# A decoder layer with eight experts on one core: the last batches' routing set into the steps of the first ten tiles, and the closing sums moved to PE

## The edit

It does five things.

- The steps of the first part end at s = 31 on DVE, 32 on PE and POOL and 33 on ACT. What is left of the last six batches is written as pieces into the expert steps: a function `beside(i, place)` on each engine lists which piece stands at which place of which tile, tiles 0 to 9. Tile 0's rows are transposed in step 32 (`rows(0)`) and taken on DVE in step 31 (`take_rows(0)`). Two pieces get another bank (`late_o`).
- `EARLY` is 23 instead of 22, which gives 15 early tiles; the late tables are worked out in tiles 10 to 12, the gates' exponential in tile 11. `MIXED` is 8: `ps_y` has one bank until tile 8. The chunks' banks are now the same in all tiles.
- SP reads the table entries of a step at its head, before its waits.
- Last stage: ACT writes two diagonal matrices for each batch, `ident` scaled by the tokens' gates, three in each tile from tile 15 on (`diagonals`). PE sums the token and the two weighted results in PSUM with three products; DVE takes the statistics from there; ACT normalizes from there into `xall`; SP issues the stores, two batches each.
- Token rows of `expert_out` are ordered by the token's place in the batch first (row = 32 p + b), so that one load brings four batches with 2 KB runs; all loads (two of two batches, seven of four) are issued at once into a buffer for all.

```diff
-    EARLY = B - 10
+    EARLY = B - 9
...
+        LOADS = [(0, 2), (2, 2)] + [(t, 4) for t in range(4, B, 4)]
+        g12 = sb("g12", [P, 2, B, D])
...
+        diag = [call[:, :, :], xhat[:, :, 0:D]]
...
-        MIXED = 4
+        MIXED = 8
+        banks = [ps_s[:, 0], ps_s[:, 1]] + [ps_t[:, k, :].rearrange("p (a b) -> p a b", a=4) for k in (1, 0)]
...
         def ps_y(n):
-            return ps_t[:, 0 if n < MIXED else n % 2, 0:TILE]
+            return ps_m[:, 1 if n < MIXED else n % 2, 0:2, :].rearrange("p a b -> p (a b)")
...
+                    if has(i, -2):
+                        first = sp.value_load(srow[0:1, i + 2:i + 3], min_val=0, max_val=E * N - TILE)
+                    if has(i, -1):
+                        up_one = expert(i + 1)
+                    if has(i, 0):
+                        down_one = expert(i)
...
-                pool.iota(iota_i[:, 0:B], pattern=[[S, B]], base=N, channel_multiplier=1).then_inc(rcst, 1)
+                pool.iota(iota_i[:, 0:B], pattern=[[1, B]], base=N, channel_multiplier=B).then_inc(rcst, 1)
...
+                    if (i, c) == (0, 0): trans_f(B + 1); trans_c(B + 1)
+                    if (i, c) == (0, 1): gram_of(B + 1); logits(B + 1); vp(B + 1)
+                    if (i, c) == (0, 3): project(B + 1)
+                    if (i, c) == (1, 1): second_out(B + 1)
+                    if (i, c) == (1, 3): ranks(B + 1); second_sum(B + 1)
...
-                for s in range(first_step, last_step + 1):
+                for s in range(first_step, B + 1):
...
+                    if s == B: rows(0)
...
+                        pe.matmul(sum_bank(t), ident[:, :], xall[:, t, :], start=True, stop=False)
+                        pe.matmul(sum_bank(t), diag[0][:, t, :], g12[:, 0, t, :], start=False, stop=False)
+                        pe.matmul(sum_bank(t), diag[1][:, t, :], g12[:, 1, t, :], start=False, stop=True).then_inc(summed, 1)
...
+                    for m in range(3 * k, min(3 * k + 3, 2 * B)):
+                        done = act.activation(diag[m % 2][:, m // 2, :], ident[:, :], ACT.Copy,
+                                              scale=(gate1, gate2)[m % 2][:, m // 2:m // 2 + 1])
...
+                    if (i, place) == (0, 3): gram_exp(B - 2)
...
+                    if (i, place) == (3, 2): gram_exp(B - 1)
...
-                    if i == 8: gate_exp()
+                    if i == 11: gate_exp()
...
+                    if (i, place) == (2, 1): stats2(B - 2); aggr2(B - 2); own_rank(B - 5)
+                    if (i, place) == (2, 3): centred(B - 2); norm2(B - 2)
+                    if (i, place) == (2, 4): row_of(B - 5); shift4(B - 3)
...
+                    if s == B - 1: take_rows(0)
```

More of the change, by code:

```diff
@@ L460, in expert_step @@
                     par = i % 2
+                    beside(i, 0)
                     if has(i, -1):
@@ L612, in second_out @@
                     pe.wait_ge(vpT_ready, b + 1)
+                    if b >= B - 2:
+                        pe.wait_ge(logits_read, b - 2)
+                        pe.matmul(late_o, gA[:, :], vpT[:, :], start=True, stop=True).then_inc(o_done, 1)
+                        return
                     pe.matmul(m1b, gA[:, :], vpT[:, :], start=True, stop=True).then_inc(o_done, 1)
@@ L744, in p_down, with rows, beside @@
                     mm.then_inc(down, 1)
+                def rows(n):
+                    par = n % 2
+                    pe.wait_ge(s_in[par], 8 * (n - par) + 16)
+                    if n == 0:
+                        pe.wait_ge(pT_ready[2], B)
+                    elif n == 1:
+                        pe.wait_ge(attT_ready, B)
+                    else:
+                        pe.wait_ge(xg_ready, n)
+                    for a in range(2):
+                        mm = pe.transpose(ps_x(n)[:, a * P:(a + 1) * P], xst[:, par, a, 0:D], ident[:, :])
+                    mm.then_inc(s_trans, 1)
+                def beside(i, c):
+                    if (i, c) == (0, 0): trans_f(B + 1); trans_c(B + 1)
[3 more added lines that the diff above has]
+                    if (i, c) == (1, 3): ranks(B + 1); second_sum(B + 1)
+                    if (i, c) == (2, 0): trans_f(B + 2); trans_c(B + 2)
+                    if (i, c) == (2, 1): vp(B + 2)
+                    if (i, c) == (3, 0): gram_of(B + 2); logits(B + 2)
+                    if (i, c) == (4, 0): second_out(B + 2)
+                    if (i, c) == (4, 2): ranks(B + 2); second_sum(B + 2)
+                    if (i, c) == (5, 0): trans_f(B + 3)
+                    if (i, c) == (5, 2): logits(B + 3)
+                    if (i, c) == (6, 0): trans_f(B + 4)
+                    if (i, c) == (6, 1): ranks(B + 3)
+                    if (i, c) == (6, 3): logits(B + 4)
+                    if (i, c) == (7, 0): trans_f(B + 5)
+                    if (i, c) == (7, 2): ranks(B + 4)
+                    if (i, c) == (8, 0): logits(B + 5)
+                    if (i, c) == (8, 3): ranks(B + 5)
+                    if (i, c) == (9, 2): all_counts()
                 def expert_step(i):
@@ L941, in expert_step @@
                         silu(i - 1, 1)
+                    beside(i, 1)
                     if has(i, 0):
                         bias(i, 1, par)
+                        if i >= FULL:
+                            diagonals(i - FULL)
+                        beside(i, 2)
                         bias(i, 2, par)
                         silu(i, 0)
+                        beside(i, 3)
                         bias(i, 3, par)
-                for s in range(first_step, last_step + 1):
+                        beside(i, 4)
+                for s in range(first_step, B + 2):
                     if ever(s - 4): copy_vp(s - 4)
@@ L968, in _ @@
                     if s == -1: other_weights()
-                for i in range(last_step - B - 2, TILES + 1):
+                for i in range(TILES + 1):
                     expert_step(i)
                 for t in range(B):
-                    q = t % R
                     act.wait_ge(nm5_ready, t // 2 + 1)
-                    act.activation(fin[:, q, :], fin[:, q, :], ACT.Identity, bias=nm5[:, q:q + 1],
-                                   scale=rs5[:, q:q + 1]).then_inc(fin_ready, 1)
-                    act.wait_ge(fin_ready, t + 1)
-                    before(act, stored[t % Q], 16 * (t // Q))
-                    act.dma_start(out[t], fin[:, q, :]).then_inc(stored[t % Q], 16)
-                for q in range(Q):
-                    act.wait_ge(stored[q], 16 * (B // Q))
+                    act.wait_ge(summed, t + 1)
+                    act.activation(xall[:, t, :], sum_bank(t), ACT.Identity, bias=nm5[:, t:t + 1],
+                                   scale=rs5[:, t:t + 1]).then_inc(fin_ready, 1)
             @block.vector
@@ L1268, in sum_y, with take_rows @@
                                       ALU.min, ALU.max).then_inc(y_ready, 1)
+                def take_rows(n):
+                    par = n % 2
+                    dve.wait_ge(s_trans, n + 1)
+                    dve.wait_ge(p_in, n + 1)
+                    before(dve, up, CH * (n - 1))
+                    dve.tensor_scalar(xg[:, par, :], ps_x(n), prt[:, n % 3, 0:1], prt[:, n % 3, 1:2],
+                                      ALU.mult, ALU.add).then_inc(xg_ready, 1)
+                    before(dve, aimed, n)
+                    dve.tensor_scalar(mine[:, :], xst[:, par, :, D + 1], ecol[:, n:n + 1], -float(N),
+                                      ALU.is_equal, ALU.mult).then_inc(own, 1)
+                    dve.wait_ge(own, n + 1)
+                    dve.tensor_tensor(dest[:, n, :], mine[:, :], xst[:, par, :, D], ALU.add).then_inc(aimed, 1)
```

290 lines of the change are left out of this document (166 added, 124 removed).

## The computation

```python
x = _layernorm(x + attn(x))                # 16 heads, decayed scores, softmax over 128 keys
x = _layernorm(x + xattn(x, ctx_1024))     # attention over features, 16 groups of 8
xf = _layernorm(x, ln_g, ln_b)             # 4096 tokens
scores, idx = top_k(xf @ router_w, 2)      # 2 of 8 experts for each token
gate = softmax(scores)
out = sum over e: gates_e * _expert(xf, e) # LayerNorm, W1, W2 (128x512), silu, Wo (512x128)
x = _layernorm(x + out)
```

## The kernel as it stood

| | us |
|---|---|
| median of 3 executions | 659.1 |
| lowest, highest | 658.13, 659.37 |
| profiled execution, own time | 660.0 |
| its span, first to last instruction | 658.3 |
| PE busy | 571.1 (87%) |
| DVE busy | 517.6 (79%) |
| ACT busy | 413.3 (63%) |
| POOL busy | 396.9 (60%) |

### Its profile

The page is one execution under the profiler, slowest core; times in us unless marked ns, Lnnn a source line. Parts: engine busy times, 40 slices in busy tenths (PEclk is TensorE's granted clock), DMA queues, the critical chain, the costliest instruction groups (busy, mean ns, idle before and its releaser), DMA issues. The chain is left out here.

```text
span 658.3 us, 18037 instructions
## 1 busy us (share of the span) xinstructions
PE 571.1 (87%) x5083; PEld 448.8 (68%) x5083; DVE 517.6 (79%) x1572; ACT 413.3 (63%) x1111; POOL 396.9 (60%) x749
## 2 busy tenths in 40 slices
PE   3689999999999999999996789989999999999100
PEld 2256777777776776777674677878889889988100
DVE  1456898889899888888995366888888888887494
ACT  2366888888888888888784333464555555554044
POOL 2562558878878878878788546434444444444263
PEclk9998999999999999999998788999999999999655
DMA  3371212113131121211102334556665666664273
GB/s 96 125 99 34 67 37 76 49 51 86 41 84 54 40 85 50 75 55 50 39 14 78 114 96 148 171 144 187 189 182 180 192 185 178 187 190 137 83 214 103
DMA packets 75648, 70.19 MB, mean 107 GB/s; under 512 B 7808, under 2 KB 58560, under 8 KB 75552
## 3 DMA queue, kind: packets, MB, share of 16 engines
q1 hardware_dynamic: 64784, 55.18, 29.6%
q0 software_dynamic: 5392, 11.01, 5.2%
q10 hardware_dynamic: 5376, 2.85, 1.4%
HBM read 53.85 MB, written 15.17 MB: 105 GB/s over the span
## 5 line engine op out<-in xcount | busy, mean ns | idle before, releaser
L1005 DVE TENSOR_TENSOR sc<-ps_s,decay 128x512 f32<-128x512 f32 x128 | 84.9, 686 | 29.5 <-PE ps_s L670 29.2
L742 PEld LDWEIGHTS ps_t<-wot,hid 128*128 128x128 f32 x624 | 93.9, 194 | 15.9 <-DVE hid L1258 5.0
L483 POOL DMA_INDIRECT expert_out<-yt,dest x78 | 81.1, 1040 | 38.0 <-issue 28.2
L742 PE MATMUL ps_t<-wot,hid 128*128 128x128 f32 x624 | 96.5, 278 | 4.4 <-DVE hid L1258 2.0
L670 PE MATMUL ps_s<-kbd,qT 32*128 32x512 f32 x256 | 76.9, 678 | 10.4 <-DMA kbd<-key_image 5.8
L797 ACT ACTIVATE pT<-ps_t 128x512 f32<-128x512 f32 x128 | 72.7, 593 | 17.1 <-PE ps_t L681 17.1
L926 ACT ACTIVATE x2c<-ps_s,prt 128x256 f32<-128x256 f32 x78 | 36.9, 473 | 69.4 <-PE ps_s L724 58.0
L681 PEld LDWEIGHTS ps_t<-ident,sc 128*128 128x128 f32 x512 | 57.5, 144 | 32.6 <-issue 30.4
L1016 DVE TENSOR_REDUCE rowmax<-sc 128x8 f32<-128x1024 f32 x64 | 78.1, 1220 | 0.7 <-issue 0.3
L882 ACT ACTIVATE sc<-sc,rowmax 128x128 f32<-128x128 f32 x256 | 77.9, 391 | 0.0
L681 PE MATMUL ps_t<-ident,sc 128*128 128x128 f32 x512 | 77.5, 285 | 0.1
(11 more groups left out here) (231 smaller groups left out, 1396.2 us busy)
## 6 DMA issues: line engine op xcount, KB each, us to landing
w2t<-in_L_ffn_W_dram SPq DMA_DIRECT2D x39, 256.0 KB, 2.7
w1t<-in_L_ffn_W_dram SPq DMA_DIRECT2D x39, 256.0 KB, 2.9
wot<-in_L_ffn_Wo_dram SPq DMA_DIRECT2D x39, 256.0 KB, 3.4
kbd<-key_image SPq DMA_DIRECT2D x32, 256.0 KB
xst<-expert_in SPq DMA_DIRECT2D x39, 130.0 KB, 2.1
g<-expert_out SPq DMA_DIRECT2D x32, 128.0 KB, 2.6
key_image<-kT SPq DMA_DIRECT2D x32, 64.0 KB, 2.0
call<-in_ctx_dram SPq DMA_DIRECT2D x8, 256.0 KB, 6.8
```

The source lines that it names most:

```text
L483: pool.indirect_dma_start(ys_dram[:, :], bass.IndirectOffsetOnAxis(ap=dest[:, n, a:a + 1], axis=0), yt[:, par, a, :], None).then_inc(y_out ...
L742: mm = pe.matmul(ps_y(i)[:, a * P:(a + 1) * P], hid[:, par, c, a * P:(a + 1) * P], wot[:, par, c, :], start=(c == 0 and a == 0), stop=(c = ...
L1005: dve.tensor_tensor(sc[:, 2 * (b % 2) + i // 2, j:j + 4, :], ps_s[:, i % 2, :, :], decay[:, :].unsqueeze(1).to_broadcast([P, 4, S]), ALU.m ...
```

## Expected

PE was taken as never idle in attention and steady tiles, DVE as full in the last stage, with 35 us lost to attention's tail. Terms -14.1 + 1.0 - 7.9 = -21.0 against 659.1 gave 638.1 us, range 629 to 648.

## Measured

Faster: a run takes 3.3% less time than it did.

The changed kernel takes **637.6 us** (median of 4, 634.83 to 641.45) against 659.0 of the kernel before (658.13 to 659.37): ratio 0.967, 95% interval 0.964 to 0.970. It is faster, 21.4 us less where 21.0 were forecast. Its profiled execution is its fastest: 634.83, span 633.1. PE is busy for 581.9 us (92%), DVE for 502.0, ACT for 433.7.

The account below looks back on a forecast made before the run.

Parts of the forecast that it names:

- Part 1: End of attention: tile 0 moved up, next held by w1t, starting at 351.0, 13.7 us earlier.
- Part 2: Tiles 0 and 1: gates delayed by table loads and batch 30's exponential; tile 2 starts at 366.3.
- Part 3: Tiles 2 to 8: 7.03 us a tile, 49.2 for seven, plus 2.0 for batch 31's exponential; tile 9 at 417.5.
- The table pair: Tile 3: two table loads for batch 31's exponential, where only 1.05 us is idle, cost 2.0 us.
- The y bank: Tiles 2 to 8: with one bank for y, PE waits 0.45 us for `sum_y` in each of seven tiles.
- The pieces: Tiles 2 to 8: leftover batch work costs 0.83 us a tile, bounds 0.2 and 2.0; rival, free at 0.2, chance 0.07.
- Part 4: Tiles 9 to 12: 28.2 us with pieces, late table and the gate's exponential; tile 13 at 445.7, 14.1 earlier.
- Part 5: Steady tiles: early table reads bring nothing, diagonals on ACT cost 1.0 us of a possible 0 to 19.8.
- Part 6: Last stage: PE becomes the bound, 31.6 us instead of 39.5, a gain of 7.9; bounds 29.4 and 51.
- the old period: Rival, first ten tiles: a step stays at 10.0 us, tile 13 at 473.1, total 665.5, slower; chance 0.05.
- the ring: Steady tile's chain bias, silu, gate, next matmul; rival: diagonals lie on it, + 18.8, total 657; chance 0.04.
- the last stage runs dense: Last stage: PE stays dense at 0.67 us a batch; rival, clock stays low, 51.0 instead of 31.6, total 657.5, chance 0.04.

Follow-up runs that it names:

- the first profile: Profiled execution of the changed kernel in its first measurement, 634.83 us with a span of 633.1; the kernel's median was 637.6 us.
- the second: Profile of the changed kernel run once more with nothing edited, span 633.2; measured 635.35 us, ratio 0.966.
- the two repeats of the kernel after: The changed kernel run again twice with nothing edited; measured 635.35 us (ratio 0.966) and 637.10 us (ratio 0.968).

## Review

### Why the prediction was right, point by point

**Part 1, tile 0.** Forecast 13.7 us earlier, ended by w1t. From batch 31's sums to tile 0 there are 2.7 and 1.0 us instead of 15.8: 13.1 to 14.8 less, and in the first profile PE's wait of 1.61 is for w1t, as said. So it is in five of the eleven profiles of kernels with the change; in the other six PE comes so late that w1t has landed or is about to, since it waited 0.9 to 1.4 us for tile 0's rows (`xst`) ahead of the last sums, a wait that I hadn't forecast. What I had at nothing: batches 3 to 31 take 1.3 to 2.0 us more than before in eight of these eleven profiles, and 0.5 to 0.6 in three. Part of it is between the sums of batches 28 and 29, 10.6 us instead of 10.2 (11.2 in the first profile, where the clock was 0.94 on average), most of the rest between those of 30 and 31, where `xst` is waited for. Whether the wider early part does this or the earlier tile 0, no run separates. Counted from batch 3, tile 0 starts 11.6 us earlier than before in the first profile and 13.5 in the second.

**Part 2, tiles 0 and 1.** Forecast 15.3, measured 15.4 and 15.5. The chain bias, load, silu, gate, load, exponential, load, silu was right, and the exponential stands at 357.25, directly behind the load at 355.96, which itself starts 0.02 us behind the silu. The Trainium skill ("ScalarE: Activation LUTs", What ACT_TABLE_LOAD costs) has a drain of about 1.38 us with each load: an estimate by it is 5.3 us for the visit with two loads. The rows show no such time on either side of the load, and leaving the visit out brought 1.6 in tiles 0 and 1 and 2.1 in tile 3; the measurement decides against the drain here.

**Part 3, tiles 2 to 8.** Forecast 51.2, measured 51.1, 50.9 and 50.7, but not by my terms. The table pair was 2.0 in the sum and is 2.07. The y bank was to cost seven times 0.45: PE waits for `yt` six times, 3.4 us in all, as sized. The pieces came out smaller than 7 x 0.83 = 5.8: about 4.9, which is a remainder (8.3 less 3.4) and no measurement. And the low clock behind tile 3, 1.3 us, was in no term of mine. My base of 5.745 a tile was 0.1 too high, another 0.8. So errors of 1.3 and of 0.9 + 0.8 cancel; that the number is right to 0.1 us is luck.

**Part 4, tiles 9 to 12.** Forecast 28.2, measured 27.2 and 26.8. I added 1.5 + 0.4 for the gate's exponential to 3.0 for the table's operations. The runs show only one of the two: they are side by side on two engines and end within 0.15 us of each other. With four tiles at 5.63 the pieces and the table's operations cost 4.3 to 4.6 us where I had 3.3, and the exponential's 1.9 fall out. I had its price from the kernel before, where DVE idled 1.41 us for it; here it doesn't idle.

**Part 5, steady tiles.** This step failed, though the total came right. "Nothing" for the head reads is 1.1 to 2.2 us, since 5.745 contained late weights that I took for the pace; and 1.0 for the diagonals is 0. Forecast +1.0, measured -2.5.

**Part 6, last stage.** Forecast 31.6, measured 33.5 to 33.9 in the unchanged kernels. PE part: I had 2.8 + 4.5 + 19.2 = 26.5 from load issue to the last sum; PE's last sum ends at 626.0, 26.4 behind the load at 599.61. That is close by luck in part: 2.8 + 4.5 = 7.3 us is about when the third load lets PE go on (7.1 in the run with PE kept busy), and behind that it is 28 batches at 0.67. The tail was mis-sized: 7.1 us instead of 5.1; ACT is done at 628.8, and the span ends 4.3 us behind that. The clock was low for the first 3.6 us of the sums, not 4.5, and I hadn't seen what hides it.

**Sum.** From batch 3 on, with the start-up scatter taken out: -13.1 up to tile 13 (forecast -14.1), -2.5 (+1.0), -6.0 (-7.9): -21.6, against -21.0; the two repeats of the kernel after give -23.5 and -22.9 on the same count, and their medians are 23.6 and 21.2 below the kernel before beside them. The total is right partly because a gain that I missed in the steady tiles pays for two that I had too high. The range is a slip: its bounds add up to 632 to 651 and not 629 to 648; 637.6 lies in both. Of the rivals, the old period never came near (7.3 us a tile from 2 to 8), the pieces weren't free (about 0.7 us a tile), the diagonals lie off the ring with three or four a tile and on it with six, and the last stage runs dense: the pattern of the Trainium skill ("TensorE: Matmul & The Clock Gate", HAM oscillation), bursts that each start low, didn't arise, as the clock is 1.00 from 610 us to PE's last sum.

Not tried: 15 early tiles against 14, the y bank alone, and the old order of `expert_out`'s rows with the new sums.

### What to carry to other kernels

Price added work by the gap that it stands in, not by the engine's busy share: three diagonals in a gap of 1.05 us were free, six were not, with at least 14 us of 50 idle either way. But where one engine is 92% busy over several tiles, moving its work about inside them brought nothing. A mean pace hides late transfers: look at single tiles before calling a pace the ring's. And a wait with two suspects, here table loads and linked DVE operations, calls for a look at the engine between them: if it idled, the row names what it waited for; if it didn't, a second chain is as long, and removing the first alone gains nothing.

### What the runs showed of the hardware that I had not expected

- A register read on SP between two transfer issues delays the later one by some 0.58 us, and a load of `wot`, which lands in 3.4 us in the median, landed as late as 5.35 us behind its issue.
- In the start-up the granted clock fell to 0.50 after idle times of 3.12 and 1.87 us and stayed at 1.00 after 1.08 and 2.62; behind tile 3, after the same wait of 2.0 us, it fell in five executions of ten (8.3 to 9.0 against 7.4 us for tile 4).
- Loads with 2 KB runs, all issued at once, reached 362 GB/s with the transfer engines full (1.02). The old last stage had 229 at 0.80, but it asked for its loads as DVE freed the buffers and stored at the same time, so this isn't a comparison of the runs' lengths.
